# TensorE's spare pieces moved between the scores and the weighing in an attention kernel on eight cores

## The diff under test

In every unit the call that does the unit's spare pieces stands ahead of the weighing, where it followed it. The pieces, their units, their banks and all waits stay.

```diff
                 if u != SCORE_LAST_IN:
                     score(u, 0)
                     score(u, 1)
+                work_beside(u)
                 for v in range(u):
                     if weighed_at(v) == u:
                         weigh(v)
-                work_beside(u)
                 if u == SCORE_LAST_IN:
                     score(u, 0)
                     score(u, 1)
```

## The program it belongs to

```python
x = x + attention(layernorm(x))        # 16 heads of 16, softmax over 2048 keys
x = x + tanh(layernorm(x) @ W @ A1 @ A2 + b)

# attention
blocked = (j <= i) & (j >= i - 16)
scores = einsum('bhqd,bhkd->bhqk', q * scale, k)
scores = where(blocked, -inf, scores)
ctx = einsum('bhqk,bhkd->bhqd', softmax(scores), v)
out = einsum('bse,fe->bsf', ctx, out_proj_weight) + out_proj_bias
```

## Baseline

| | before |
|---|---|
| time, median of 3 runs | 299.7 us (299.37 to 299.82) |
| the profiled execution's own time | 300.44 us |
| span of the slowest core in the profile | 298.6 us (cores 296.2 to 298.6) |
| granted TensorE clock, by core | 0.993 to 0.999 |
| TensorE busy | 282.5 us, 95% |
| ScalarE busy | 258.3 us, 86% |
| VectorE busy | 164.6 us, 55% |
| GpSimd busy | 20.2 us, 7% |

### Profiler output for the unedited kernel

The page is one execution under the profiler, slowest core; times in us unless marked ns, Lnnn a source line. Parts: engine busy times, 40 slices in busy tenths (PEclk is TensorE's granted clock), DMA queues, the critical chain, the costliest instruction groups (busy, mean ns, idle before and its releaser), DMA issues.

```text
span 298.6 us, 5314 instructions; the slowest of 8 cores (296.2 to 298.6 us)
## 1 busy us (share of the span) xinstructions
PE 282.5 (95%) x2047; PEld 86.4 (29%) x2047; DVE 164.6 (55%) x363; ACT 258.3 (86%) x293; POOL 20.2 (7%) x70
## 2 busy tenths in 40 slices
PE   8698999999999999999999999999999999899982
PEld 8454132122233212211112332122122222232651
DVE  6788887574532164399379533330469344461371
ACT  3569899999999999999998999999999999878321
POOL 7000120100000011000000000000000001000060
PEclk9799999999999999999999999999999999999999
DMA  4752115010140010101020000010000000000004
GB/s 114 195 178 55 53 56 176 2 53 0 47 151 0 2 35 30 45 2 55 9 73 25 2 0 2 1 55 1 0 2 0 2 0 0 2 0 2 0 11 138
DMA packets 12981, 11.76 MB, mean 39 GB/s; under 512 B 1860, under 2 KB 12944, under 8 KB 12952
## 3 DMA queue, kind: packets, MB, share of 16 engines
q1 hardware_dynamic: 12536, 11.11, 12.1%
q10 hardware_dynamic: 416, 0.26, 0.3%
HBM read 5.77 MB, written 1.57 MB: 25 GB/s over the span
## 4 chain that ended last, share of the span: by engine, by line
PE 75%; ACT 12%; DVE 6%; issue 3%; DMA 2%; POOL 0%; DVEq 0%
PE banks L1390 34%; PE banks L1366 19%; ACT probs L1262 11%; PE banks L1428 5%; PE banks L1442 4%; PE banks L1464 3%; DMA xin<-in_x 2%; PE banks L1457 2%; PE banks L1470 2%; PE banks L1417 1%; PE banks L1575 1%; PE banks L1293 1%; PE banks L1528 1%; PE banks L1314 1%; DVE parts L784 1%
## 5 line engine op out<-in xcount | busy, mean ns | idle before, releaser
L1262 ACT ACTIVATE probs<-banks 128x1024 f32<-128x1024 f32 x256 | 242.0, 1045 | 13.0 <-PE banks L1366 10.6
L1390 PE MATMUL banks<-probs,vs 128*32 128x512 f32 x1024 | 135.8, 604 | 1.2 <-DVE probs L915 0.7
L1366 PE MATMUL banks<-qs,ks 49*128 49x512 f16 x512 | 80.1, 382 | 2.1 <-ACT probs L1262 0.5
L1390 PEld LDWEIGHTS banks<-probs,vs 128*32 128x32 f32 x1024 | 20.5, 108 | 52.9 <-ACT probs L1262 30.0
L1366 PEld LDWEIGHTS banks<-qs,ks 49*128 49x128 f16 x512 | 16.3, 94 | 63.9 <-ACT probs L1262 38.9
L915 DVE TENSOR_TENSOR probs<-probs,allowed 128x576 f32<-128x576 f32 (+2 forms) x36 | 24.1, 679 | 12.8 <-ACT probs L1262 12.6
L864 DVE TENSOR_SCALAR qk_f<-banks,bias_qk 128x512 f32<-128x512 f32 x10 | 7.5, 751 | 25.3 <-PE banks L1428 25.2
L876 DVE SCALAR_TENSOR_TENSOR vs<-banks,bias_v 128x128 f32<-128x128 f32 x32 | 7.0, 282 | 21.5 <-PE banks L1442 21.5
L1428 PE MATMUL banks<-xt,ws 128*128 128x512 f16 x60 | 17.6, 383 | 0.3 <-issue 0.2
L1442 PEld LDWEIGHTS banks<-ws,xt 128*128 128x128 f16 x192 | 10.9, 98 | 18.9 <-issue 15.9
L1442 PE MATMUL banks<-ws,xt 128*128 128x128 f16 x192 | 14.9, 220 | 0.0
(11 more groups left out here) (177 smaller groups left out, 202.8 us busy)
## 6 DMA issues: line engine op xcount, KB each, us to landing
ks<-parts SPq DMA_DIRECT2D x42, 64.0 KB, 2.6
xin<-in_x SPq DMA_DIRECT2D x5, 512.0 KB, 5.7
qs<-parts SPq DMA_DIRECT2D x18, 64.0 KB, 2.6
w_qkv<-in_w_qkv_t SPq DMA_DIRECT2D x3, 256.0 KB, 5.9
out<-xin SPq DMA_DIRECT2D x4, 128.0 KB, 2.6
out<-xin SPq DMA_DIRECT2D x1, 512.0 KB, 3.2
xin<-in_x SPq DMA_DIRECT2D x1, 256.0 KB, 5.9
xin<-in_x ACTq DMA_DIRECT2D x1, 256.0 KB, 6.3
```

Of the source, the lines that this page charges most:

```text
L1262: act.activation(probs[:, u % RING, 2 * slot:2 * slot + 2].rearrange("p c q -> p (c q)"), score_banks(2 * u + slot).rearrange("p c q -> p ...
L1366: last = pe.matmul(score_banks(slot)[:, e], ks[rows, pair, kb * P:(kb + 1) * P], qs[rows, pair, qc * CHUNK:(qc + 1) * CHUNK], start=True, ...
L1390: last = pe.matmul(banks[32 * c:32 * c + 32, out_bank(g)], vs[:, kb, at:at + 2 * HD], probs[:, u % RING, c], start=begin, stop=end)
```

## A guess before measuring

TensorE was taken to bound the kernel. New idle time of 8 x 0.39 + 4 x 1.07 = 7.4 us, less some 3 us, gave 299.7 + 4.4 = 304.1 us, range 300.8 to 307.3 us.

## Timing with the edit

New time over old: 1.0194, so slower.

The changed kernel took 305.62 us (median of 4 runs, 304.86 to 305.81) beside 299.76 us (299.37 to 300.16): a ratio of 1.0194, 95% interval 1.0167 to 1.0221, 5.9 us slower. In the profiled executions the span of the fastest core rose from 296.2 to 301.3 us and that of the slowest from 298.6 to 302.9 us. The time is that of the slowest core. The spans of the fastest cores (5.1 us apart) are the cleaner measure, since in both kernels some cores (2, 5 and 6 before, 2 after) show a granted TensorE clock of 0.79 from 8 to 16 us, ahead of the first scores, where the others show 1.00.

The account below looks back on a forecast made before the run.

Parts of the forecast that it names:

- what bounds the kernel: Whole loop: TensorE bounds the kernel where the change acts; three quarters of the chain that ended last are its own.
- the wait at a switch: First spare piece of a batch at unit 28: waits for VectorE's copy to empty the left bank, a stall of 0.39 us.
- the late case: Unit 60, VectorE late to the bank: stall of 1.30 us, 1.07 us more than before; assumed in a third of twelve units.
- The term of 7.4 us for the twelve: New TensorE idle time in the twelve units where a spare batch begins: 8 x 0.39 + 4 x 1.07 = 7.4 us.
- ScalarE's store of scored slots: Scored slots in store feed ScalarE over short stalls; with TensorE ahead at unit 60, some 3 us taken off.
- the 4.4 us left of the 7.4: Whole kernel: the new idle time expected to reach the end, added to 299.7 us.
- in most units nothing changes: Units outside the twelve: TensorE does the same pieces between scores in either order, so no change in most units.

## Looking back

### Why the prediction was right, and where it missed

**The main cause.** The change made TensorE wait for banks that VectorE had not emptied yet, because it took away the weighing (the product of exponentials and values, L1390, about 1.0 us) that stood between a bank's last use and its next. That happens at the twelve switches, the units at which the weighing has just gone over to the other output bank and spare pieces begin in the one it left, and at two late units, 117 and 119, whose spare pieces need a bank with earlier spare results in it. A unit is one of 128 rounds of scores, weighing and spare pieces, and its step is the time from its scores to those of the next unit. From the first scores to the last these steps grew by 4.97 us: the switches lost 3.75 us, units 117 and 119 lost 1.92, and the rest gained some 0.7. With the old order put back in those fourteen units and the new one kept elsewhere, the kernel took 299.97 us beside 298.89 us before (ratio 0.9994 to 1.0052); the whole change took 305.62 beside 299.76.

**Right: what bounds the kernel.** The prediction said that TensorE sets the pace of the loop. ScalarE's waits for scores went from 10.6 to 14.2 us, and the late units' waits came off the time when they were taken away: with the new order everywhere and VectorE's copy moved ahead of its mask in units 117 and 119 the kernel took 301.22 us, and its fastest core 297.7 us against 301.3 for the change alone.

**Right: the wait at a switch.** The prediction said that the first spare piece at a switch would stall for the copy of the left bank, by 0.39 us where VectorE is in time. The steps of six of the twelve switches grew by 0.36 to 0.38 us each, and at unit 36, whose rows the prediction had read as unit 28's, TensorE stood idle 0.32 us ahead of the piece.

**Mis-sized: the late case.** The prediction took a third of the switches for late ones, at which VectorE comes late to the bank, at 1.07 us each, read off unit 60. Unit 60's step grew by 0.28 us, since the new order also brings the spare results to VectorE sooner, and VectorE comes to the bank sooner. Only unit 8 was near that size (0.93 us on the core whose trace is read here, 0.38 to 1.02 on others). The term of 7.4 us for the twelve measured 3.75 us. That the earlier results are what made it small was seen by giving the new order to the twelve switches alone: their steps grew by 7.25 us and the kernel took 307.24 us beside 298.89, more than the whole change added. That this comes close to the 7.4 us is in part luck: in the trace of the kernel before, VectorE reached the bank 0.53 to 1.47 us after the scores began at eight of the twelve switches, so late cases were more than a third, and most of them smaller than the one of unit 60 (1.34 us).

**Wrong: that ScalarE's store of scored slots takes off some 3 us.** From unit 9 on, what each switch lost stayed in the starts of all later scores, to within 0.02 us, but for 0.16 us. These came back in the way meant, at unit 54, where TensorE had run ahead of ScalarE and its scores had waited for an exponential (the four matmuls took 0.76 us from 127.35 before, and 0.60 as elsewhere after). Otherwise scored slots in store can keep ScalarE busy over a stall, but they give no time back to TensorE, which sets the pace. That the 4.4 us left of the 7.4 came near the measured 3.75 us of the switches, and near the 5.9 us of the whole, was luck.

**Wrong: that in most units nothing changes.** The prediction compared the work between one unit's scores and the next's, which is the same in either order. But a spare piece can wait for a result that hangs on the scores of the unit before. At units 117 and 119 it waits for a copy, the copy follows a mask in VectorE's queue, and the mask waits for the exponential of the unit before. From those scores to that piece TensorE now has a weighing less to do, so its wait rose from 0.79 to 1.72 us at unit 117 and from 0.31 to 1.31 us at unit 119. Unit 5 went the other way: there the weighing had waited 0.71 us for a mask, and with the spare pieces ahead of it the step was 0.97 us shorter. These terms, 1.92 us lost and 0.97 us gained, were missing from the sum.

**The sum.** 304.1 us were forecast and 305.62 us measured, 5.9 us above the kernel before. The steps account for 4.97 us of the 5.9 us, and the fastest cores' spans for 5.1 us. The rest, about 0.8 us, lies in which core is the slowest and how disturbed it was; the fall of TensorE's clock on three cores, told of below, is a likely part of it, which no run isolates.

### What to carry to other kernels

An order of independent work on one engine is not free just because the sum of the work between two fixed points is the same: each piece has a producer on another engine, and the order sets how much work covers that producer's delay. Filler belongs where its inputs are surely ready, and work that is ready long since (here a weighing of scores from four units ago) belongs right behind a hand-over, the point at which a bank has to be emptied by another engine first. When a wait ends in a short copy, look at what stands ahead of the copy in its engine's queue: here moving a mask behind such a copy at two units shortened TensorE's way from scores to scores by 3.15 us.

### What the runs showed of the hardware

In the profiled execution of the changed kernel the granted clock of TensorE fell on three of the eight cores (3, 5 and 7) at the end of its longest wait or just behind it, the 1.72 us of unit 117. Core 3 by windows (from and to in us, length, busy time of PE, PEld, DVE, ACT and POOL with instructions, granted clock, DMA share, GB/s):

```profile
252.00:256.00 4.00, 2.28 (x22) 0.47 (x14) 1.92 (x4) 3.43 (x4) 0.00 (x0) 1.00 0.00 0
256.00:260.00 4.00, 4.00 (x24) 0.73 (x18) 0.92 (x3) 1.94 (x2) 0.00 (x0) 0.57 0.01 4
```

TensorE was busy 2.28 of 4.00 us, and in the next 4 us the granted clock was 0.57 on average, most of it the lower of the two levels (1.2 of 2.4 GHz). The other five cores waited as long at that unit and show 1.00. The Trainium skill (TensorE: Matmul & The Clock Gate, Part 1, "What's actually happening") says that the clock is either full or half and is set by how busy the array has been; the rows fit that, as a mean of 0.57 lies between the two levels. Some cores kept the clock with the same wait, so when a core loses it is left open. With the old order at units 117 and 119, core 3 has this instead:

```profile
252.00:256.00 4.00, 3.28 (x27) 0.69 (x20) 1.95 (x3) 3.59 (x5) 0.00 (x0) 1.00 0.00 0
256.00:260.00 4.00, 3.69 (x26) 0.93 (x28) 2.19 (x5) 3.63 (x4) 0.00 (x0) 1.00 0.01 4
```

TensorE was busy 3.28 of the 4.00 us, the clock stayed at 1.00, and it did so on all eight cores there. With the new order at the switches alone, the wait of unit 68 was 1.59 us, and behind it two of the eight cores (2 and 4) lost the clock in the same way (0.57 from 160 to 164 us on core 2). A longer wait of TensorE can thus be followed by a second cost, slower matmuls; that the wait brings it about is not shown, as most cores with the same wait kept the clock. On core 3 the second cost was small, because the next wait shrank by it: the wait at unit 119 was 0.27 us there, where a core that kept its clock had 1.31 us. On core 5 that wait was still 1.10 us, and its loop took 258.62 us against 257.26 to 257.32 on cores 1, 2, 4 and 6.
